# Attention outputs: turned sums copied out by ScalarE and divided by GpSimd, in place of VectorE

### Which function is being tuned?

```python
scores = jnp.einsum('bhqd,bhkd->bhqk', q, k) * scale
mask = jnp.triu(jnp.full((t, t), NEG, jnp.float32), k=1)
attn = jax.nn.softmax(scores + mask, axis=-1)
out = jnp.einsum('bhqk,bhkd->bhqd', attn, v)
```

### Which lines change?

ScalarE copies the turned bank to `U` in SBUF and hands the bank back by a semaphore of its own, `turn_free`. GpSimd takes the power -1 of the denominators and multiplies. VectorE only counts the bank. In the step behind a turn TensorE computes the third maxima tile, which takes the turned bank's place, after both halves of the scores instead of between them. ScalarE's copy stands before the exponentials of the third step of a chunk.

```diff
--- before.py
+++ after.py
@@ -1260,7 +1260,9 @@
         mrow = r.sb("mrow", [2 * MR, NC, P], BF16)
         ones = r.sb("ones", [4, 2 * CH], BF16)
         O = r.sb("O", [P, CH])
-        rden = r.sb("rden", [P, 2, CT, GH])
+        U = r.sb("U", [P, CT, GH, 32])
+        rden = r.sb("rden", [P, CT, GH])
+        minus = r.sb("minus", [P, CT, GH])
         ST = r.ps("ST", [P, 4, CH])
         MX = r.ps("MX", [P, 3, CH])
         OV = r.ps("OV", [P, CH])
@@ -1273,6 +1275,7 @@
         mt_done, mrow_ready = r.sem("mt_done"), r.sem("mrow_ready")
         ov_done, o_ready, tr_done = r.sem("ov_done"), r.sem("o_ready"), r.sem("tr_done")
         above_ready = r.sem("above_ready")
+        turn_free, u_ready, u_free = r.sem("turn_free"), r.sem("u_ready"), r.sem("u_free")
         vg_ready, vg_free, steps, consts = r.sem("vg_ready"), r.sem("vg_free"), r.sem("steps"), r.sem("consts")
         PIECES = ((0, 1, 0), (0, 1, 2)), ((1, 0, 0), (2, 1, 0))
         LOADS = 16 * 2 * 2 * 3
@@ -1334,19 +1337,30 @@
                 t_out = OUT_TURN[j]
             return t_max, t_out
 
+        def turn_bank(c):
+
+            j = next(q for q in OUT_TURN if OUT_TURN[q] == c)
+            return (AT + GH * (j + 1) + sum(q <= j for q in MAX_TURN) + sum(q < j for q in OUT_TURN)) % 3
+
+        def out_before(j, old):
+
+            return (j - 1) % NS in OUT_TURN and old is not None
+
         def pe_group(pe, mxg, old, first=False):
 
 
 
-            def maxima(c, n, p, half):
+            def maxima(c, n, p, half, behind_turn=False):
+
                 rr, w = n % CT, c - n // CT
                 cols = (rr + 1) * P if w == c else CH
                 if p == half == rr == 0 and c == NC - 1:
                     pe.wait_ge(in_q[mxg[1]][w], LOADS)
                     pe.sem_inc(in_q[mxg[1]][w], -LOADS)
                 k = slice(64 * half, 64 * half + MAIN)
-                pe.wait_ge(mx_free, 1)
-                pe.sem_inc(mx_free, -1)
+                bank = turn_free if behind_turn else mx_free
+                pe.wait_ge(bank, 1)
+                pe.sem_inc(bank, -1)
                 pe.matmul(MX[:, u[0] % 3, 0:cols], Q[k, 0, mxg[1], c, p, rr * P:(rr + 1) * P],
                           K[k, 0, mxg[1], w, p, 0:cols], start=True, stop=True).then_inc(mx_done, 1)
                 u[0] += 1
@@ -1399,9 +1413,11 @@
                              mp[:].rearrange("p s n x -> p (s n x)"), identb[:]).then_inc(mt_done, 1)
                 u[0] += 1
 
-            def turn_out():
-                pe.wait_ge(mx_free, 1)
-                pe.sem_inc(mx_free, -1)
+            def turn_out(again):
+
+                bank = turn_free if again else mx_free
+                pe.wait_ge(bank, 1)
+                pe.sem_inc(bank, -1)
                 for j in range(CT):
                     mm = pe.transpose(MX[:, u[0] % 3, j * P:(j + 1) * P], O[:, j * P:(j + 1) * P], ident[:])
                 mm.then_inc(tr_done, 1)
@@ -1424,10 +1440,12 @@
                         pe.wait_ge(m_in[c], 32)
                         pe.sem_inc(m_in[c], -32)
                     scores_t(eg, e, 0)
-                if mxg is not None:
+                if mxg is not None and not out_before(j, old):
                     maxima(*MSTEPS[j], 1, 0)
                 if eg is not None:
                     scores_t(eg, e, 1)
+                if mxg is not None and out_before(j, old):
+                    maxima(*MSTEPS[j], 1, 0, True)
                 if mxg is not None:
                     maxima(*MSTEPS[j], 1, 1)
                 eg, e = before_at(j, mxg, old)
@@ -1443,7 +1461,7 @@
                     if mxg is None and t_out == 0:
                         pe.wait_ge(o_ready, 1)
                         pe.sem_inc(o_ready, -1)
-                    turn_out()
+                    turn_out(mxg is None and t_out == 1)
 
         def act_out(act, c):
 
@@ -1454,10 +1472,21 @@
             if c == 0:
                 act.sem_inc(vg_free, 1)
 
+        def act_turned(act, bank):
+
+            act.wait_ge(tr_done, 1)
+            act.sem_inc(tr_done, -1)
+            act.wait_ge(u_free, 1)
+            act.sem_inc(u_free, -1)
+            act.activation(U[:].rearrange("p r h d -> p (r h d)"), MX[:, bank], ACT.Copy).then_inc(turn_free, 1)
+            act.drain().then_inc(u_ready, 1)
+
         def act_group(act, first=False):
 
             for e, (c, n) in enumerate(ESTEPS):
                 r0 = (n - CT * c) * P if n >= CT * c else 0
+                if e == HEADS_AT[c] + 2 and not (first and c == NC - 1):
+                    act_turned(act, turn_bank((c + 1) % NC))
                 for p in range(2):
                     for half in HALVES[p]:
                         act.wait_ge(st_done, 1)
@@ -1487,19 +1516,6 @@
                 dve.sem_inc(mrow_ready, 1)
                 dve.sem_inc(mx_free, 1)
                 u[0] += 1
-
-            def out(c, eg):
-                dve.wait_ge(tr_done, 1)
-                dve.sem_inc(tr_done, -1)
-                turned = MX[:, u[0] % 3].rearrange("p (r h d) -> p r h d", r=CT, h=GH)
-                u[0] += 1
-                ch.link(dve.reciprocal(rden[:, c % 2], turned[:, :, :, DA]))
-                for j in range(CT):
-                    last = dve.tensor_tensor(
-                        V[:, bass.ds(eg[0], 1), c * CT + j, 64 * eg[1]:64 * eg[1] + 64].rearrange("p a (h d) -> p (a h) d", h=GH),
-                        turned[:, j, :, 0:DA],
-                        rden[:, c % 2, j].unsqueeze(2).broadcast_to([P, GH, DA]), ALU.mult)
-                last.then_inc(mx_free, 1)
 
             u = [0 if first else AT]
             for j in range(NS if mxg is not None else LAG + 2):
@@ -1520,7 +1536,7 @@
                 if t_max is not None:
                     row(t_max)
                 if t_out is not None:
-                    out(t_out, mxg if t_out == NC - 1 else old)
+                    u[0] += 1
 
         def pool_vg(pool, i, a):
 
@@ -1530,7 +1546,7 @@
             last.then_inc(vg_ready, 1)
             pool.drain()
 
-        def pool_group(pool, fresh):
+        def pool_group(pool, mxg, old, fresh=None):
             ch = Chain(pool, mp_steps)
 
             def pieces():
@@ -1540,14 +1556,30 @@
                 ch.link(pool.tensor_tensor(mrest[:], mneg[:], mp[:, :, 0], ALU.subtract))
                 ch.link(pool.tensor_copy(mp[:, :, 1], mrest[:]))
                 pool.tensor_tensor(mp[:, :, 2], mrest[:], mp[:, :, 1], ALU.subtract).then_inc(mp_ready, 1)
-
-            pieces()
-            if fresh is not None:
-                pool.wait_ge(vg_free, 1)
-                pool.sem_inc(vg_free, -1)
-                pool_vg(pool, fresh[0], fresh[1])
-            for _ in range(NC - 1):
-                pieces()
+                pool.drain()
+
+            def out(c, eg):
+
+                pool.wait_ge(u_ready, 1)
+                pool.sem_inc(u_ready, -1)
+                ch.link(pool.tensor_tensor(rden[:], U[:, :, :, DA], minus[:], ALU.pow))
+                for j in range(CT):
+                    last = pool.tensor_tensor(
+                        V[:, bass.ds(eg[0], 1), c * CT + j, 64 * eg[1]:64 * eg[1] + 64].rearrange("p a (h d) -> p (a h) d", h=GH),
+                        U[:, j, :, 0:DA], rden[:, j].unsqueeze(2).broadcast_to([P, GH, DA]), ALU.mult)
+                ch.link(last)
+                pool.sem_inc(u_free, 1)
+
+            for j in range(NS if mxg is not None else LAG + 2):
+                if mxg is not None and j in ENDS.values():
+                    pieces()
+                t_out = turns_at(j, mxg, old)[1]
+                if t_out is not None:
+                    out(t_out, mxg if t_out == NC - 1 else old)
+                if j == LAG + 3 and fresh is not None:
+                    pool.wait_ge(vg_free, 1)
+                    pool.sem_inc(vg_free, -1)
+                    pool_vg(pool, fresh[0], fresh[1])
 
         with nc.Block() as block:
             @block.sync
@@ -1586,11 +1618,15 @@
                 for a in range(2):
                     pool.drain()
                     pool_vg(pool, 0, a)
-                pool_group(pool, None)
+                pool.memset(minus[:], -1.0)
+                pool.sem_inc(u_free, 1)
+                pool.drain()
+                pool_group(pool, (0, 0), None)
                 with pool.Fori(0, N2 - 1) as i:
-                    pool_group(pool, (i + 1, 0))
-                    pool_group(pool, (i + 1, 1))
-                pool_group(pool, None)
+                    pool_group(pool, (i, 1), (i, 0), (i + 1, 0))
+                    pool_group(pool, (i + 1, 0), (i, 1), (i + 1, 1))
+                pool_group(pool, (N2 - 1, 1), (N2 - 1, 0))
+                pool_group(pool, None, (N2 - 1, 1))
 
             @block.scalar
             def _(act):
@@ -1603,6 +1639,7 @@
                     act_group(act)
                 act_group(act)
                 act_out(act, 0)
+                act_turned(act, (AT + NC - 1) % 3)
 
             @block.tensor
             def _(pe):
```

### Where does the old version spend its time?

One profiled execution on the slowest core, in us unless ns is written; L12 is line 12 of the kernel. 1 busy time (PEld: TensorE's weight loads), 2 busy tenths in 40 slices (PEclk: granted clock), 3 DMA queues, 4 the chain that ended last, 5 costly groups with the idle time before them and its releaser, 6 DMA issues. The chain is left out here.

```text
span 2618.2 us, 45235 instructions
## 1 busy us (share of the span) xinstructions
PE 2256.0 (86%) x13293; PEld 1201.7 (46%) x13293; DVE 1669.6 (64%) x4089; ACT 1359.8 (52%) x2999; POOL 253.6 (10%) x421
## 2 busy tenths in 40 slices
PE   4569999898999977999999999999977688888778
PEld 2235555654666641343333333333334455555545
DVE  5788887635244348888888878888628354463223
ACT  2345555433233330766666666666746455556445
POOL 1011110000000001000000000000015000007201
PEclk7889999999999985999999999999988899999889
DMA  3000000020010113110111101110000100000000
GB/s 106 9 25 17 17 9 9 8 73 21 1 49 25 49 48 96 49 38 22 31 28 35 35 21 38 26 27 2 2 33 1 33 9 9 9 18 26 24 25 9
DMA packets 81981, 72.62 MB, mean 28 GB/s; under 512 B 21222, under 2 KB 79135, under 8 KB 81734
## 3 DMA queue, kind: packets, MB, share of 16 engines
q1 hardware_dynamic: 75782, 65.93, 8.6%
q0 software_dynamic: 3648, 2.15, 0.4%
q10 hardware_dynamic: 2304, 1.58, 0.2%
HBM read 50.05 MB, written 25.79 MB: 29 GB/s over the span
## 5 line engine op out<-in xcount | busy, mean ns | idle before, releaser
L1465 ACT ACTIVATE att_Pr<-att_ST 128x512 f32<-128x512 f32 (+3 forms) x1280 | 586.8, 541 | 282.1 <-ACTq L1464 266.8
L1480 DVE TENSOR_REDUCE att_mx<-att_MX 128x1 f32<-128x512 f32 x768 | 474.9, 683 | 25.5 <-DVEq L1476 24.3
L1350 PE MATMUL att_MX<-att_K,att_Q 48*128 48x512 bf16 (+3 forms) x1280 | 375.1, 362 | 49.7 <-PEq L1349 46.1
L1367 PE MATMUL att_ST<-att_Q,att_K 51*128 51x512 bf16 (+7 forms) x2560 | 396.2, 349 | 13.2 <-PEq L1365 10.7
L1387 PE MATMUL att_OV<-att_Pr,att_Vg 128*32 128x512 f32 (+3 forms) x2560 | 304.1, 547 | 0.1
L1481 DVE CUSTOM_DVE_ANT_0 att_MX<-att_MX,att_above 128x384 f32<-128x384 f32 (+3 forms) x512 | 238.1, 520 | 60.9 <-DVEq L1476 53.5
L1350 PEld LDWEIGHTS att_MX<-att_K,att_Q 48*128 48x128 bf16 x1280 | 99.7, 94 | 367.9 <-issue 346.9
L1367 PEld LDWEIGHTS att_ST<-att_Q,att_K 51*128 51x128 bf16 (+1 forms) x2560 | 150.4, 94 | 106.7 <-issue 54.2
L509 PE MATMUL mix_pF<-mix_xm,cmw_Wfk 128*128 128x512 f32 x256 | 122.4, 631 | 19.4 <-ACT mix_kf L571 9.9
L954 PE MATMUL fq_pF<-fq_fT,fq_w1T 128*128 128x512 f32 x256 | 112.3, 593 | 3.1 <-issue 1.6
L527 PE MATMUL mix_pO<-cmw_Wfv,mix_kf 128*128 128x256 f32 x512 | 112.1, 380 | 2.5 <-ACT mix_sg L580 2.5
(11 more groups left out here) (353 smaller groups left out, 3597.9 us busy)
## 6 DMA issues: line engine op xcount, KB each, us to landing
qk_pieces<-fq_piece SPq DMA_DIRECT2D x48, 256.0 KB, 3.0
att_Q<-qk_pieces SPq DMA_DIRECT2D x384, 32.0 KB, 1.8
att_K<-qk_pieces SPq DMA_DIRECT2D x336, 32.0 KB, 1.8
mix_xin<-in_x SPq DMA_DIRECT2D x8, 512.0 KB, 3.8
mix_xres<-in_x SPq DMA_DIRECT2D x8, 512.0 KB
out<-x SPq DMA_DIRECT2D x8, 512.0 KB, 3.0
hT<-in_w SPq DMA_DIRECT2D x2, 1024.0 KB, 7.9
mod_wmod<-in_L_wmod SPq DMA_DIRECT2D x1, 1536.0 KB
```

The costliest lines, as they stand in the source:

```text
L1350: pe.matmul(MX[:, u[0] % 3, 0:cols], Q[k, 0, mxg[1], c, p, rr * P:(rr + 1) * P], K[k, 0, mxg[1], w, p, 0:cols], start=True, stop=True).the ...
L1367: mm = pe.matmul(ST[:, 2 * p + half, r0:], K[k, part, eg[1], n // CT, p, n % CT * P:(n % CT + 1) * P], Q[k, part, eg[1], c, p, r0:], start ...
L1465: act.activation(Pr[:, e % 2, 2 * half + p, r0:], ST[:, 2 * p + half, r0:], ACT.Exp).then_inc(p_ready, 1)
L1480: return dve.tensor_reduce(best, part, AX.X, ALU.max)
```

### How long did it take before?

| what | value |
|---|---|
| measured time, median of 3 | 2622.75 us |
| the profiled execution's own time | 2619.91 us |
| its span | 2618.2 us |
| TensorE matmul busy | 2256.0 us (86%) |
| VectorE busy | 1669.6 us (64%) |
| ScalarE busy | 1359.8 us (52%) |
| GpSimd busy | 253.6 us (10%) |
| attention (995 to 1935 us): TensorE, VectorE, ScalarE, GpSimd busy | 889, 763, 600, 40 us |

### What happened to the run time?

About level: a run takes 0.43% less time than it did.

The changed kernel took 2613.13 us in the median of five runs (2606.55 to 2614.54), against 2622.35 us for the kernel before beside it (2620.54 to 2624.23). The ratio is 0.9957, with a 95% interval of 0.9947 to 0.9967: 0.3% to 0.5% faster. The profiled execution took 2614.35 us, with a span of 2611.8 us.

A forecast was written before the change was run, and what follows sets the result against it. VectorE was taken to set attention's pace at full-width maxima; 7 groups x 3 turns x 0.6 = 13 us gained, less about 1.5 us at the stage's end, gave 2610 us, range 2601 to 2620.

The forecast's parts named there:

- the loss at the end: End of the attention stage: the last turn goes through ScalarE and GpSimd in series, costing about 1.5 us.
- up to 20 us: Attention stage: the gain over 7 groups x 3 turns if the 0.3 us behind each turn is not lost, instead of 13 us.
- VectorE's share of the hole at a turned output: Between maxima at a turn: reciprocal and multiplies leave VectorE's queue, which has a 1.87 us hole where 0.19 is usual.
- TensorE's transposes as a floor: At a turn: the transposes still stand between two steps, so VectorE could resume about 0.9 us earlier.
- the 0.35 us put in: At a turn: about 0.35 us for the first maxima matmul before VectorE could resume.
- The 0.3 us said to be lost in the step behind a turn: Step behind a turn: some 0.3 us lost, an estimate, as its third maximum comes after both halves of the scores.
- The net of the two terms: At a turn: 0.9 us earlier less some 0.3 us lost leaves 0.6 us, 13 us over 7 groups x 3 turns.
- the fourth turn of a group gains nothing: One of four turns per 40 steps, before 128-wide maxima: TensorE is the limit there, so no gain.
- ScalarE's copy delays next to nothing: At each turn: ScalarE's 616 ns copy mostly fits before the next scores, about 0.9 us after the transposes.
- the way to a slower kernel that the forecast named: Copy and drain, about 0.8 us, delay exponentials and scores at 32 turns: 26 us added, 2635 us; chance of slower 0.11.

### Why was the prediction right, and where a step of it missed?

The forecast was 2610 us, in a range of 2601 to 2620 us; measured were 2613.13 us, and 2610.57 us when the kernel was run again. Direction and size hold. That the time came so near is in part luck: the gain and the loss at the end were both put too small, so they partly cancel, and neither the scatter of the runs nor the light stage was in the sum. The forecast's "up to 20 us" (21 turns at 0.9 us, which is 18.9) is near the 20.3 us measured by chance as well, since a third of these came from a turn that it had put at nothing.

- **Main cause: VectorE's share of the hole at a turned output is gone.** The forecast said that VectorE sets the pace in steps with full-width maxima, and that reciprocal and multiplies in its queue keep it from them. With the division moved to GpSimd, the hole in VectorE's maxima fell from 1.87 us to 1.15 us, and the first to the last maxima took 862.1 us instead of 882.4 us. When VectorE got the division back, reading the copy in SBUF, with the early bank signal and TensorE's new order left in place, it took 922.1 us and the kernel 2665.35 us. TensorE's new order alone gave 881.8 us. So the gain hangs on the moved division. The order carries little by itself and adds 5 us of the 20 on top of the moved division. How much of the gain the bank's early return brings was not separated: in the kernel with the division back, VectorE also had to wait for the copy, and its hole grew to 2.72 us.
- **Not the whole hole was VectorE's.** The forecast took TensorE's transposes as a floor, and so expected 0.9 us a turn of the 1.87 us. It was 0.72 us: from the start of the transposes to the first maxima matmul it is 0.59 us, as forecast, and from the start of the first maxima matmul to VectorE's start it is 0.54 us, not the 0.35 us put in. This term was sized too high by 0.2 us.
- **The 0.3 us said to be lost in the step behind a turn weren't lost.** VectorE's next step follows after the usual 0.19 us. TensorE's new order has its part here: with the third maxima tile in its old place, that gap is 0.42 us and the maxima take 867.6 us. The net of the two terms is 0.7 us a turn, 14.7 us over the 21 turns, where 0.6 us and 13 us were forecast.
- **The step that failed: the fourth turn of a group gains nothing.** It stands in front of 128-wide maxima, where the forecast took TensorE to be the limit. But before the change TensorE itself stood there in five of seven groups, 0.60 to 0.76 us for the bank that VectorE was still dividing from. The turn gave 0.93 us in the mean, 6.5 us over seven groups, a third of the stage's gain. TensorE's new order alone gave 0.1 us there, and the moved division without the new order 0.77 us. Where TensorE is the limit, it can gain from a wait of its own that goes; the forecast looked for VectorE's holes only.
- **The end of the stage cost 4.2 us and not 1.5 us.** The mechanism was right (the last output now goes through ScalarE and GpSimd in series), the term was mis-sized: GpSimd's power takes 2.90 us on 128x16 elements, which the forecast had put in without a row for it. With this one output put back on VectorE the stretch fell from 6.6 us to 2.3 us and the kernel took 2603.37 us, 7.2 us less than the changed kernel beside it.
- **ScalarE's copy delays next to nothing, as forecast.** The exponentials behind it start 1.67 us after the transposes' start, where it was 1.37 to 1.54 us before; the way to a slower kernel that the forecast named, 0.8 us lost at each of 32 turns, did not come.
- **Sum.** In the attention stage 20.3 us were gained and 4.2 us lost, 16 us net where 12 us were forecast. Of that, 9.2 us arrived in the first comparison of medians and 13.6 us in the second. 0.8 us of the rest lie outside the span. In the first pair of traces 8.0 us went in the light stage, whose code is the same; the kernel before, traced twice, takes 253.9 us there once at a granted clock of 0.93, and 260.8 us once at 0.89. The two levels of the clock are 1.2 and 2.4 GHz, and in the two traces of either kernel the stretches at the lower one lie at different places. Some 2 us of that stage come back in both traces of the changed kernel, at the same rounds, so they are not the clock's; their cause is open.

The Trainium skill ("TensorE: Matmul & The Clock Gate", section "What's actually happening") says that the clock gate follows TensorE's recent activity on a count that runs freely and doesn't begin anew with a kernel, so that the same kernel can meet it differently. The two traces of the kernel before agree in so far as they differ, with 253.9 and 260.8 us for one stage; no run here shows the count itself.

### What carries over to other kernels?

A hole in the busiest engine's queue is only worth what remains when the engine in front of it is taken at its own pace: subtract the other engine's work that stands in the same place (here 1.15 of 1.87 us) before counting the gain. Look as well for where the other engine waits on what the moved work held, here a bank that was given back only with the last multiply; a third of the gain came at a place where the first engine was not the limit. Work moved to a slow engine is free only while nobody waits for it, so the last instance, at the end of a stage, is worth leaving on the fast one (4.3 us here).

### What did the runs show that was not expected?

- GpSimd's power on 128x16 float32 elements takes 2.90 us each time (2901 to 2909 ns in 32), a subtraction on the same shape 0.22 us.
- With the division on VectorE behind ScalarE's copy, 0.85 us more at a turn behind step 11 stood beside 39.7 us over the stage: a pair of turns four steps apart lost up to 6.4 us, with ScalarE, VectorE and TensorE waiting in turn.
- Eleven microseconds lie between the fastest and the slowest of 17 runs of the kernel before (2617.63 to 2628.67 us), about as much as the change gives.
- In a later stage that the change doesn't touch, VectorE idles 0.5 us instead of 0.15 us between two short instructions, in the same four of 50 rounds in both traces of the changed kernel. The cause is open.
- The measured time is 1.7 to 1.8 us over the span in all 43 runs with a span on record whose last turned output is divided by VectorE, and 2.3 to 2.7 us in all 17 where GpSimd divides it (2610.04 against 2607.4 us in the changed kernel's second trace). What takes these 0.8 us outside the span stays open.
